# Passage into the LSTM stage: four additions with statistics in a row on VectorE, the reflection behind them, and the norm's shift made on GpSimd

### Which function is being tuned?

```python
h = jnp.maximum(_layernorm(x, axis=-1), 0.0)
x = x + _L0_gnn_ref(h, adj, ...)                 # ends with a batch norm of its output
h = jnp.maximum(_layernorm(x, axis=-1), 0.0)     # mean and variance of 128 features
x = x + _L1_gnn_ref(h, adj, ...)
...
# _L1_gnn_ref
h = jax.nn.relu(jnp.einsum('ts,bsh->bth', adj, x @ Wg0 + bg0))
h = jax.nn.relu(jnp.einsum('ts,bsh->bth', adj, h @ Wg1 + bg1))
for p in range(1, MAX_SKIP + 1):                 # LSTMs over windows of p nodes
    ...
# _L2_gnn_ref, needed later: eigenvectors of the graph's Laplacian
_, U = jnp.linalg.eigh(L_norm)
```

### What does the change do?

The first norm's variance, negated mean, root and shift are four GpSimd instructions per chunk. VectorE's additions and statistics for the four chunks stand ahead of the remaining reflections, no longer woven into the first of them, and without the shifts. VectorE's planning clock begins at 8.5 in place of 0.5. The planned times move a little; with them the second `agg` comes ahead of the first `g0` in TensorE's stream.

```diff
-C_DVE = Order(B_DVE.end, [(0, n) for n in ["add"] + LN + ["bias"]]
+C_DVE = Order(B_DVE.end, [(0, n) for n in ["add", "stats", "aggr", "bias"]]
...
-C_POOL = Order(A_POOL.end, [(0, n) for n in LNP + ["h"]])
+C_POOL = Order(A_POOL.end, [(0, n) for n in ["var", "minus", "rstd", "shift", "h"]])
...
-BEGINS = 0.5
+BEGINS = 8.5
...
-LEAD_IN = {"bn": (0.0, 0.75), "turn": (1.0, 0.75), "add": (2.0, 2.0), "shift": (5.4, 2.0), "norm": (5.6, 2.0),
-           "agg": (7.4, 2.2), "aggT": (8.6, 2.3), "g0": (9.4, 2.4), "relu0": (10.5, 2.5), "g1": (11.3, 2.6),
+LEAD_IN = {"bn": (0.0, 0.75), "turn": (1.0, 0.75), "norm": (5.4, 2.0),
+           "agg": (7.2, 2.1), "aggT": (8.5, 2.2), "g0": (9.3, 2.4), "relu0": (10.5, 2.5), "g1": (11.3, 2.6),
            "g1T": (12.5, 2.6), "agg2": (13.3, 2.6), "bias": (14.5, 2.6)}
...
-                    act.wait_ge(dve_done[k], C_DVE.at(0, "shift"))
+                    act.wait_ge(pool_done[k], C_POOL.at(0, "shift"))
...
+            def first_norm(k):
+                g = nc.gpsimd
+                var, minus = lnp[:, k, 4, :], lnp[:, k, 1, :]
+                pool.wait_ge(dve_done[k], C_DVE.at(0, "aggr"))
+                g.tensor_scalar(var, mv[:, k, :, 1], EPS, None, ALU.add).then_inc(pool_done[k], 1)
+                g.tensor_scalar(minus, mv[:, k, :, 0], -1.0, None, ALU.mult).then_inc(pool_done[k], 1)
+                pool.wait_ge(pool_done[k], C_POOL.at(0, "var"))
+                g.tensor_tensor(rstd[:, k, :], var, mh[:, 0:TPC], ALU.pow).then_inc(pool_done[k], 1)
+                pool.wait_ge(pool_done[k], C_POOL.at(0, "rstd"))
+                g.tensor_tensor(shift[:, k, :], minus, rstd[:, k, :], ALU.mult).then_inc(pool_done[k], 1)
...
             for k in range(NK):
-                layer_norm_roots(0, k, C_POOL, C_DVE)
+                first_norm(k)
...
-                for at, name, k in lead_in("add", "shift", "bias"):
-                    if name == "add":
-                        yield max(at, there[0, k, "turn"])
-                        first_add(k)
-                    elif name == "shift":
-                        yield at
-                        shift_of(0, k, C_POOL)
-                    else:
-                        yield max(at, there[0, k, "agg2"])
-                        bias(0, k)
+                for at, name, k in lead_in("bias"):
+                    yield max(at, there[0, k, "agg2"])
+                    bias(0, k)
...
             dclock[0] = BEGINS
+            for k in range(NK):
+                add(0, k, l1_bank(k), C_PE.at(0, "turn"))
+                dve.wait_ge(dve_done[k], C_DVE.at(0, "add"))
+                for _ in stats_of(0, k, C_DVE):
+                    pass
             first_row(REFLECTED)
```

### Where does the old version spend its time?

One profiled execution on the slowest core, in us unless ns is written; L12 is line 12 of the kernel. 1 busy time (PEld: TensorE's weight loads), 2 busy tenths in 40 slices (PEclk: granted clock), 3 DMA queues, 4 the chain that ended last, 5 costly groups with the idle time before them and its releaser, 6 DMA issues.

```text
span 875.5 us, 16741 instructions
## 1 busy us (share of the span) xinstructions
PE 788.4 (90%) x5555; PEld 558.8 (64%) x5555; DVE 678.0 (77%) x3251; ACT 520.0 (59%) x1015; POOL 353.0 (40%) x514
## 2 busy tenths in 40 slices
PE   2888997998999999997898889989899999999998
PEld 1444444745687456963557634567689789789796
DVE  3898897898889997999999987735876676467373
ACT  2889664566567675675664464594666466444632
POOL 4676552465556655567454576500302112002000
PEclk9999999999999999999999999999999999999999
DMA  8000000000000000000000000000000100100101
GB/s 360 21 0 1 1 1 0 1 1 1 1 1 1 1 1 1 1 1 0 1 0 1 1 0 1 1 1 1 2 2 1 50 2 1 50 3 1 50 1 49
DMA packets 3413, 13.54 MB, mean 15 GB/s; under 512 B 512, under 2 KB 512, under 8 KB 2688
## 3 DMA queue, kind: packets, MB, share of 16 engines
q1 hardware_dynamic: 3328, 12.48, 3.6%
HBM read 8.28 MB, written 4.19 MB: 14 GB/s over the span
## 4 chain that ended last, share of the span: by engine, by line
PE 52%; DVE 33%; ACT 6%; POOL 5%; issue 4%; DMA 0%; DVEq 0%; SPq 0%; ACTq 0%; POOLq 0%
PE PS L559 51%; POOL BIG L1382 2%; DVE X L2314 2%; ACT BIG L1174 2%; ACT T L1080 1%; DVE PS L1764 1%; DVE PS L1766 1%; DVE Fq L1882 1%; DVE Z L1771 1%; DVE Z L1768 1%; DVE Z L1809 1%; DVE stats L2058 1%; DVE Z L1819 1%; DVE seg L1883 1%; DVE ST L2103 1%
## 5 line engine op out<-in xcount | busy, mean ns | idle before, releaser
L559 PE MATMUL PS<-BIG,wts 128*128 128x256 f32 (+2 forms) x888 | 276.8, 448 | 9.2 <-ACT BIG L1174 5.7
L1382 POOL TENSOR_TENSOR BIG<-BIG 128x256 f32<-128x256 f32 (+2 forms) x220 | 210.7, 967 | 148.2 <-ACT BIG L1174 83.7
L1174 ACT ACTIVATE BIG<-PS,lbias 128x256 f32<-128x256 f32 (+2 forms) x312 | 162.5, 560 | 103.0 <-PE PS L559 100.8
L559 PEld LDWEIGHTS PS<-BIG,wts 128*128 128x128 f32 x888 | 164.8, 193 | 76.4 <-issue 36.6
L559 PE MATMUL PS<-H,wts 128*128 128x256 f32 (+2 forms) x312 | 111.0, 484 | 9.9 <-POOL H L1382 4.7
L559 PE MATMUL PS<-T,wts 128*128 128x512 f32 x192 | 97.4, 628 | 3.9 <-ACT T L1072 3.6
L2415 DVE TENSOR_TENSOR BIG<-PS,BIG 128x512 f32<-128x512 f32 x112 | 72.9, 687 | 33.2 <-PE PS L559 30.7
L1295 POOL TENSOR_SCALAR rstd<-mv 128x4 f32<-128x4 f32 x28 | 6.4, 230 | 221.5 <-DVE mv L2086 221.2
L559 PEld LDWEIGHTS PS<-H,wts 128*128 128x128 f32 x312 | 56.7, 194 | 43.8 <-issue 18.6
L1080 ACT ACTIVATE T<-X,shift,rstd 128x128 f32<-128x128 f32 x192 | 78.3, 483 | 10.3 <-POOL shift L1324 9.5
L1072 ACT ACTIVATE T<-PS 128x512 f32<-128x512 f32 (+1 forms) x96 | 48.4, 523 | 56.9 <-PE PS L559 56.5
(11 more groups left out here) (356 smaller groups left out, 1354.1 us busy)
## 6 DMA issues: line engine op xcount, KB each, us to landing
X<-x_in SPq DMA_DIRECT2D x4, 1024.0 KB, 16.1
out<-X SPq DMA_DIRECT2D x16, 256.0 KB, 2.1
wts<-w_in SPq DMA_DIRECT2D x1, 3542.0 KB, 13.2
cst<-cst_in SPq DMA_DIRECT2D x1, 419.0 KB, 3.2
AA<-adj_in SPq DMA_DIRECT2D x2, 16.0 KB, 2.0
```

Source lines behind the costliest of these rows:

```text
L559: return nc.tensor.matmul(o, l, r, start=start, stop=stop)
L1174: nc.scalar.activation(LB[:, q, {"i": I_, "g": G_, "f": F_, "o": O_}[g], 0:n], PS[:, 3 * q + rank[q] % 3, 0:n], ACT.Tanh if g == "g" else ...
L1382: nc.gpsimd.tensor_tensor(out, a, b, op).then_inc(pool_set[q], 1)
```

### How fast was the old version?

| what | value |
|---|---|
| median of 3 runs | 876.48 us (875.52 to 878.06) |
| profiled execution, its own time | 877.65 us |
| its span | 875.5 us |
| TensorE busy | 788.4 us (90%) |
| VectorE busy | 678.0 us (77%) |
| ScalarE busy | 520.0 us (59%) |
| GpSimd busy | 353.0 us (40%) |
| chain that ended last | PE 52%, DVE 33%, ACT 6%, POOL 5%, issue 4% |

### Faster or slower?

New time over old: 0.9964, so close to no change.

| | before | after |
|---|---|---|
| median of 10 runs | 876.27 us (875.02 to 878.06) | 872.91 us (871.03 to 874.94) |
| ratio after / before | | 0.9964, 95% interval 0.9954 to 0.9974 |
| span of the profiled execution | 875.5 us | 872.1 us |
| first transpose starts on TensorE, first gate of the LSTM starts on ScalarE | 139.44, 170.00 us | 139.72, 166.67 us |
| the passage, the difference of the two | 30.56 us | 26.95 us |

The kernel became 3.2 us faster (2.3 to 4.0). The passage is 3.61 us shorter, and what follows the first gate takes 705.5 us before and 705.4 us after, so in these two traces the whole gain lies in the passage. From 156.38 us on (152.40 after), VectorE's stream is instruction for instruction the old one.

The account below looks back on a forecast made before the run. Set 0's single chain from additions through normalization to TensorE's products was taken to bound the passage before the LSTM. 1.5 + 2.4 = 3.9 us at most, less about 0.3, gave 3.6 and 872.9 us, range 870.8 to 875.6.

Parts of the forecast that it names:

- the second and third at 2.2: Set 0's normalizations before the LSTM: second and third start about 2.2 us earlier, the first 1.5 us.
- the term for the earlier norms: Chain before the LSTM: first addition starts 1.5 us sooner, at about 139.95, and the first normalization 1.5 us earlier.
- The clock's term: TensorE before 150.56: shorter gaps keep the clock full, three products save about 0.8 us each, together 2.4 us.
- the end of the old fall: TensorE in the kernel before: granted clock read as 0.50 from about 149 to 155.6 us.
- The order's term: TensorE's stream: the new order of `agg` and `g0` gives back about 0.3 us.
- The displaced reflection: VectorE: its vector needs about 2.2 us, is there at about 150.4; TensorE asks at about 152, so it isn't missed.
- The rival: LSTM stage: VectorE's woven steps placed differently make TensorE wait for a reflection or addition, about 879 us; slower 0.08.

Follow-up runs that it names:

- three products without use: Changed kernel with three in place of seven products without use ahead of the first `agg`, all else as in the changed kernel: ratio 0.9988 (0.9975 to 1.0001).
- five products without use: Changed kernel with five in place of seven products without use ahead of the first `agg`: ratio 0.9974 (0.9964 to 0.9985).

### Why was the prediction right in its sum and wrong in its terms?

- The main cause of the 3.4 us between the medians (876.27 to 872.91 us) is that VectorE makes the first additions and their statistics in a row, with the next steps of the reflection behind them and no longer ahead of them and between them, so that the norms (the normalizations of the four chunks on ScalarE) start sooner. The passage, counted from the first transpose on TensorE to the first gate of the LSTM on ScalarE, fell from 30.56 to 26.95 us, by 3.61. Four more products without use in the old kernel held TensorE's clock and made its passage 28.85 us: the clock was worth 1.71 us. The changed kernel with TensorE's old order had a passage of 26.05 us, also at full clock, so the earlier norms were worth 2.80 us. The new order costs the other 0.90 us. That 1.71 + 2.80 - 0.90 gives 3.61 proves nothing by itself, since these are the differences from one kernel to the next, and another sequence of steps would share the gain out otherwise: a fall of the clock in the changed kernel cost 0.62 us of passage with three products without use, and 1.28 with five. In the kernel's time the one with three lost 2.1 us, and where the rest of that comes from stays open.
- The 2.80 us are those of the additions in a row together with the shift on GpSimd. With the shift put back on VectorE and the additions left in a row, the passage was 27.01 us in place of 26.95, so the row is enough.
- The forecast of 872.9 us came from 1.5 us for the earlier norms, 2.4 us for the clock and 0.3 us given back by the order. All three terms were mis-sized, and the errors cancelled, which was luck: 1.3 us too little, 0.7 us too much, and 0.6 us too little given back.
- The step that failed first was to count the first norm's start (1.5 us) as what the chain gains, though the forecast itself had the second and third at 2.2. After the first transpose the first norm came 1.63 us sooner, the second 2.39 and the third 2.81 (from 11.39 to 8.58 us). With full clock and the old order it is the third that holds the first `g1`, since the ReLU that feeds `g1` stands behind it in ScalarE's stream, and there the first `g1` moved by as much, from 13.67 to 10.85 us. In the old kernel and in the changed one the ReLU waited a little longer for `g0`, 0.20 and 0.15 us beyond the norm. The first norm set the pace in none of these four kernels.
- The Trainium skill, "TensorE: Matmul & The Clock Gate", lists ScalarE's queue in the table at its head as strictly first in, first out. By that rule the ReLU cannot pass the norm, and the traces agree: in the old kernel with four more products without use, `g0` is done at 152.14 us and the ReLU starts at 152.84, as the third norm ends (151.28 + 1.65 us).
- Two sizes in the term for the earlier norms were off in opposite directions. The first addition came 1.3 us sooner and not 1.5. The forecast kept 2.08 us for an addition with statistics, which was the distance of the first two in the old kernel; the next ones stood 2.62 and 2.27 us apart there, with the reflection's steps between them, and in a row all take about 1.90.
- The clock's term took three products at 0.8 us each. They did shrink by 2.5 us in the kernel that only held the clock, but the third norm hid part of that, and the passage gave 1.71 us. That the clock would stay at full level was right: TensorE's longest gap between the transposes and the first `g1` went from 1.94 us to 0.79 us, and the granted clock from 0.50 (1.2 GHz) to 1.00 (2.4 GHz). The forecast read the end of the old fall as 155.6 us. The window from 155 to 156 has a mean clock of 0.61, which puts it at 155.8, and nothing in the sum hangs on it.
- The Trainium skill, "TensorE: Matmul & The Clock Gate", section "Why this matters for your kernels", asks that idle gaps between bursts of products be kept short, or the clock goes back to half. The gap that it allows is longer than any of the gaps here, and there the measurement decides: with five products without use in the changed kernel the clock fell behind gaps of 1.23 and 0.79 us around one `agg`, and with TensorE's old order it stayed full behind a single one of 1.18 us. These are one trace each, so whether the length of one gap or their sum decides is not shown.
- The order's term was 0.3 us. The first `g1` lost 0.26 us by the swap of the first `g0` and the second `agg`, but the new planned times also swap a later `agg` with `g1` and a later `g0` with `g1`, and behind the first `g1` another 0.64 us went. The diff of the planned times does not show this; the sorted order does.
- The moved shift brings nothing once the additions are in a row. Alone in the old kernel it made the passage 1.79 us shorter, since each shift had stood behind the next chunk's addition and statistics, and since the fall of the clock was shorter too.
- Right were the parts on what would not be lost. The displaced reflection hands over its vector at 150.5 us, and TensorE asks for it at 151.8. The rival, a displaced step in the LSTM stage, did not come: behind the passage VectorE's stream is the same and the rest takes 705.4 us against 705.5.

### What carries over to other kernels?

When several chunks pass a chain of in-order engines, ask which chunk's step stands ahead of the first chunk's next step on each engine; at full clock the third chunk's norm set the pace here, not the first's. Price a fallen clock by the products that others wait for, and test it apart with products without use in the gaps. When an order comes from sorted planned times, read the sorted list, since shifts of 0.1 to 0.5 us in the planned times swapped three pairs of products and cost 0.9 us.

### What did the runs show of the hardware that was not expected?

The same stream meets the half clock far from any change, in some executions and not in others. The first two windows are of the kernel before, the next two of that kernel with the four more products at 142 to 150 us; behind the passage the two are the same program:

```profile
550.00:560.00 10.00, 9.45 (x30) 6.26 (x31) 9.15 (x52) 3.04 (x6) 4.36 (x6) 0.83 0.00 0
620.00:630.00 10.00, 7.49 (x156) 5.07 (x155) 6.53 (x21) 5.26 (x14) 1.27 (x2) 0.83 0.01 3
```

```profile
550.00:560.00 10.00, 10.00 (x37) 6.78 (x37) 9.48 (x45) 5.07 (x10) 5.53 (x8) 1.00 0.00 0
620.00:630.00 10.00, 7.99 (x159) 6.83 (x160) 7.68 (x32) 6.20 (x13) 2.83 (x5) 1.00 0.01 3
```

The mean clock of 0.83 comes from a stretch at half level inside the window, in both stretches of one trace and in neither of the other. From the first gate to the end the first takes 705.5 us and the second 702.7 us. Of the eight traces four fall in both windows (before, after, the old order, three idle products: 704.2 to 705.5 us from the first gate on) and four in neither (702.2 to 703.2 us), though all eight fall elsewhere, as near 500 us.

This isn't a matter of the kernel alone. The kernel before ran 29 times beside the one with four more products, and its mean granted clock went from 0.983 to 0.992. The 17 executions with at most 0.985 took 876.2 to 878.9 us, median 878.1, and the nine with at least 0.988 took 874.9 to 877.4, median 875.9. So one and the same program differs by about 2 us with its mean clock. Whether the earlier passage makes these falls more or less likely cannot be told from one trace of each kernel, and stays open. This scatter is why a whole-kernel time resolves about 1 us here, and why the terms above are read from the passage.
